# TensorE's order of work in layer 0 of a two-layer graph network: oldest group first, newest group's transposes last

### Which function is being tuned?

```python
# layer 0: h = relu(layernorm(x)); e = edge_attr_64
h = jnp.concatenate([e, x[senders], x[receivers]], axis=-1)
h = jax.nn.relu(h @ We1 + be1)
h = jax.nn.relu(h @ We2 + be2)
e_new = h @ We3 + be3
agg = jax.ops.segment_sum(e_new, receivers, num_segments=N)
# then a three-step network on [x, agg] for each node, added to x
# layer 1
logits = x_u[edge_src] + x_v[edge_dst] + var_c
q = jax.nn.softmax(logits, axis=-1)
...
    agg = jax.ops.segment_sum(q[:, m:m + 1] * x_sep, edge_src, num_segments=num_v)
    y = y + agg @ var_w[m]
```

### Which lines change?

TensorE's body in layer 0 calls the same four steps in the opposite order. Nothing else differs.

```diff
             def body0w(t, j):
+                back(segment_w, t, j, 3)
+                back(layer2_w, t, j, 2)
+                back(layer1_w, t, j, 1)
                 back(turn_w, t, j, 0)
-                back(layer1_w, t, j, 1)
-                back(layer2_w, t, j, 2)
-                back(segment_w, t, j, 3)
```

### Where does the old version spend its time?

The page is one execution under the profiler, slowest core; times in us unless marked ns, Lnnn a source line. Parts: engine busy times, 40 slices in busy tenths (PEclk is TensorE's granted clock), DMA queues, the critical chain, the costliest instruction groups (busy, mean ns, idle before and its releaser), DMA issues.

```text
span 2144.6 us, 51346 instructions
## 1 busy us (share of the span) xinstructions
PE 1575.0 (73%) x9785; PEld 1092.5 (51%) x9785; DVE 1247.5 (58%) x5335; ACT 971.2 (45%) x3005; POOL 1576.4 (74%) x1665
## 2 busy tenths in 40 slices
PE   4798999999999999899945555555555555555555
PEld 3465665565555555566534444444444444444444
DVE  6454443353444444434437777777777777777776
ACT  5343333343333333333325555555555555555553
POOL 6757777777777777767757777777777777777774
PEclk7899998898998998988955555555555555555555
DMA  5544454454444444434433333333333333333332
GB/s 118 110 105 102 101 105 99 88 108 103 98 96 102 101 103 96 106 84 98 99 94 101 102 103 101 101 102 102 102 101 102 103 102 101 100 102 102 101 102 70
DMA packets 374639, 215.24 MB, mean 100 GB/s; under 512 B 305867, under 2 KB 347789, under 8 KB 374556
## 3 DMA queue, kind: packets, MB, share of 16 engines
q0 software_dynamic: 65280, 110.69, 21.6%
q1 hardware_dynamic: 308972, 102.77, 20.6%
q10 hardware_dynamic: 304, 0.83, 0.1%
HBM read 207.27 MB, written 6.80 MB: 100 GB/s over the span
## 4 chain that ended last, share of the span: by engine, by line
POOL 41%; PE 27%; issue 23%; DMA 6%; DVE 1%; ACT 1%; POOLq 1%; SPq 0%; ACTq 0%; DVEq 0%
POOL G L729 32%; POOL X L718 9%; PE bank L1697 6%; PE bank L1676 6%; PE bank L1706 5%; DMA X<-table_src,slot_s 4%; PE bank L1687 3%; PE bank L1716 2%; PE bank L1698 2%; DMA HK<-keys 1%; DMA keys<-no_key_i 0%; PE bank L1735 0%; POOLq L379 0%; PE bank L1773 0%; DMA x<-in_x 0%
## 5 line engine op out<-in xcount | busy, mean ns | idle before, releaser
L729 POOL DMA_INDIRECT G<-table_node_and_list,slot_s x806 | 764.9, 949 | 252.7 <-issue 245.5
L718 POOL DMA_INDIRECT X<-table_src,slot_s x734 | 704.4, 960 | 247.5 <-issue 204.9
L1860 PE MATMUL bank<-Q,G 128*64 128x128 f32 x1614 | 410.7, 427 | 389.7 <-DVE Q L1525 389.7
L1860 PEld LDWEIGHTS bank<-Q,G 128*64 128x64 f32 x1614 | 309.9, 223 | 407.1 <-DVE Q L1525 263.6
L991 ACT ACTIVATE EX<-L,most 128x8 f32<-128x8 f32 x807 | 183.6, 290 | 428.4 <-DVE most L1496 427.2
L1676 PE MATMUL bank<-filler 128*128 128x384 bf16 x1076 | 372.5, 346 | 2.6 <-ACT st_raw L859 2.4
L1278 DVE TENSOR_TENSOR sT<-sT,bank 65x16 f32 x269 | 45.2, 168 | 549.6 <-PE bank L1716 504.3
L899 ACT COPY XT<-bank 128x384 f32<-128x384 f32 x269 | 128.9, 479 | 303.7 <-PE bank L1687 292.9
L1697 PE MATMUL bank<-XT,w_ex 128*64 128x384 f32 x522 | 247.6, 559 | 0.0
L1706 PEld LDWEIGHTS bank<-w,H 65*128 65x128 f32 x1614 | 233.6, 205 | 0.0
L906 ACT ACTIVATE H<-bank 64x384 f32<-64x384 f32 x269 | 130.2, 484 | 209.1 <-PE bank L1698 207.9
(11 more groups left out here) (206 smaller groups left out, 2064.6 us busy)
## 6 DMA issues: line engine op xcount, KB each, us to landing
KBT<-in_dst SPq DMA_DIRECT2D x536, 72.0 KB
HK<-keys SPq DMA_DIRECT2D x269, 96.0 KB
X<-in_edge_attr SPq DMA_DIRECT2D x268, 96.0 KB
G<-table_node_and_list,slot_s POOLq DMA_INDIRECT x806
X<-table_src,slot_s POOLq DMA_INDIRECT x734
BW<-table_dst_parts SPq DMA_DIRECT2D x269, 6.0 KB
UW<-table_logit_src_parts SPq DMA_DIRECT2D x269, 0.8 KB
table_node_and_list<-sm SPq DMA_DIRECT2D x2, 640.0 KB
```

What stands on the lines that cost most here:

```text
L718: pool.indirect_dma_start(X[:, j, q, D:2 * D], None, tA, bass.IndirectOffsetOnAxis(ap=slot_s[:, j, q:q + 1], axis=0)).then_inc(gat_a[0][j] ...
L729: pool.indirect_dma_start(G[:, j, q, :], None, tH, bass.IndirectOffsetOnAxis(ap=slot_s[:, j, q:q + 1], axis=0)).then_inc(g_gather[j], 16)
L1860: last = pe.matmul(bank[2 + j % 2][0:D, 0:WM], G[0:P, j, q, 0:D], Q[:, j % 2, q].rearrange("p m n -> p (m n)"), start=(q == 0), stop=(q == ...
```

### How fast was the old version?

| | before |
|---|---|
| time, median of 3 runs (lowest, highest) | 2136.22 us (2131.94, 2141.85) |
| the profiled execution: its time, its span | 2146.33 us, 2144.6 us |
| TensorE matmul, busy | 1575.0 us (73%) |
| VectorE, busy | 1247.5 us (58%) |
| ScalarE, busy | 971.2 us (45%) |
| GpSimd, busy | 1576.4 us (74%) |
| chain that ended last: GpSimd, TensorE, issue, DMA | 41%, 27%, 23%, 6% |

### What was expected?

Before, TensorE and GpSimd ran nearly level in layer 0; after, a serial stretch through ScalarE sets each group's pace. 269 x (5.7 - 3.83) = 503 us more gives 2640 us, range 2380 to 2980.

### Did it help?

Change in run time: +31.9%.

| | before | after |
|---|---|---|
| time, median | 2139.03 us (4 runs) | 2813.09 us (4 runs, 2807.52 to 2841.28) |
| ratio, 95% interval | | 1.3185 [1.3132, 1.3238] |
| the profiled execution: its time, its span | 2146.33 us, 2144.6 us | 2808.62 us, 2806.9 us |

What follows compares the result with a forecast made beforehand.

Steps and rivals of the forecast that it cites:

- That H2 stands behind the XT copy on ScalarE, and TensorE's next step needs it: Layer 0: the segment product of g-2 needs H2 of g-2, queued on ScalarE behind the XT copy of g.
- A serial stretch of about 1.46 us in each group: Layer 0, ScalarE's four pieces: 1.49 us summed, taken as 1.46; a group 4.5 us at full clock, 6.9 at half.
- the filler ahead of the segment product: TensorE, layer 0: only this filler hides in the serial stretch; 0.25 us taken off at half clock.
- That the idle time brings the half clock: TensorE, layer 0: about 1.2 us idle per group was expected to make full and half clock alternate.
- How often the clock is down: TensorE, layer 0: the two clock levels alternate, at some 5.7 us a group.
- the pace before: Layer 0 before the change: ScalarE served 206 groups in 790 us, 3.83 us each.
- The way to the other side: If ScalarE delivers H2 while TensorE awaits gathers, the shorter pipeline takes 22 us: 2115 us; chance of faster 0.03.

### Why was the prediction right, and where its size was off?

The main cause of the measured slowdown, 2139 to 2813 us, is that TensorE's steps were turned round and ScalarE's were not: in every group the segment product waits for H2, which ScalarE makes only after the XT copy of the newest group. With both turned round the kernel took 2143.88 us. Against the kernel before in the same series of runs (2135.10 us), 219 us of the loss are the wait itself and 459 us the half clock that came with it: with products on constant data in the wait, which hold the clock up, the changed kernel took 2353.80 us in place of 2813.09 us.

**That H2 stands behind the XT copy on ScalarE, and TensorE's next step needs it:** forecast, and shown. The segment products waited 243 us in all for H2, having waited for nothing before. With ScalarE's three steps turned round too, and TensorE's new order kept, the kernel took 2143.88 us, 1.0031 [0.9996, 1.0066] of the kernel before. ScalarE held an H2 step whose input had been ready for 2.8 us (816.69 to 819.48 us) until the XT copy ahead of it had run. The Trainium skill (TensorE: Matmul & The Clock Gate, "Architectural detail: the array is 16× 32×32, not 1× 128×128") calls ScalarE's queue a strict FIFO and lets TensorE pull weight loads ahead of its products; for ScalarE the trace agrees in these 2.8 us.

**A serial stretch of about 1.46 us in each group, from the transposes over ScalarE's four pieces (XT copy, index copy, H1, H2) to the segment product:** right in size. A group takes 4.47 us at full clock (4.5 forecast) and 6.98 us at half clock (6.9 forecast), where TensorE alone needed 3.07 and 5.71 us in the kernel before; that is 1.40 and 1.27 us more. The forecast said that the filler ahead of the segment product hides in the stretch, but took it off at half clock only (1.46 - 0.25 = 1.21 us) and not at full clock. ScalarE's four pieces overlap more than was assumed: the stretch from the end of the transposes to the segment product was 1.33 us.

**That the idle time brings the half clock:** forecast, and shown in two ways. With the idle time filled by products on constant data (seven in place of one) and the stretch unchanged, the granted clock in layer 0 went from 0.62 to 1.00 and the time from 2813.09 to 2353.80 us. With the idle time cut instead, by moving only H2 ahead of the XT copy on ScalarE, the granted clock was 0.99 and the time 2180.43 us (one run). The Trainium skill (TensorE: Matmul & The Clock Gate, "A second HAM failure mode: psum-queue depth-cycling") reports a kernel whose many short idle times between groups of products make the clock swing between its two levels; the trace agrees, with some groups at 4.47 us and others at 6.98 us.

**How often the clock is down:** here the prediction's sum missed. It took 5.7 us as the mean group, which is half of the groups at each level; measured were 6.22 us, which as a mixture of the two levels is (6.22 - 4.47) / (6.98 - 4.47) = 0.70 of the groups at half clock. Counted from copy to copy, 145 of 268 steps took 6.8 to 7.1 us and 55 took 4.3 to 4.6 us; most of the others lay between. That term was too small by 0.52 x 269 = 140 us. On top of it, the pace before was taken as 3.83 us from a stretch that leaves out the faster first groups (3.14 us each from 70 to 168 us), where the mean of layer 0 is 3.75 us, worth another 20 us. Together they are most of the 173 us between the forecast 2640 us and the measured 2813 us. The measured time stayed within the range only because the range had been drawn up to half clock throughout.

**The way to the other side,** 22 us to be had from the shorter pipeline if ScalarE were in time, did not show. With both orders turned round ScalarE was in time, yet GpSimd waited for indices 45.8 us (42.6 us before, of which 22.0 us lay between 170 and 960 us), and the time was the same within its interval. With ScalarE's order matching it, TensorE's turned order cost nothing that shows, and the three gathers of a group, issued 1.25 us apart, set the pace again: TensorE's transposes waited for them 61.6 us (51.4 us before).

What stays open: why more than half of the groups ran at half clock, while others with gaps as long ran at full clock. The runs show that filling or shortening the gap keeps the clock up; they don't show what decides between the two levels from group to group.

### What carries over to other kernels?

In a software pipeline over several engines, plan the order of the steps inside the body for the producing and the consuming engine together: here both orders took the same time (1.0031) where the two engines matched, and the mismatch cost 674 us. When one engine's body is turned round, look for the step that now comes first there, and see what its input stands behind on the other engine. On TensorE look at such a wait twice, once as time and once as clock: here the time itself was 219 us and the clock 459 us. Where a wait can't be taken away, products on constant data in it can pay, as they did here (2813.09 to 2353.80 us).

### What did the runs show of the hardware?

- In the changed kernel TensorE waited for H2 244 times between 80 and 1720 us, 240.0 us in all, up to 1.2 us at a time, and its granted clock was 0.62. With only H2 taken out from behind the XT copy on ScalarE, it waited for H1 instead, 232 times between 80 and 1100 us, 98.8 us in all, up to 0.5 us at a time, and the clock was 0.99. That is higher than in the kernel before (0.92 from 80 to 1060 us), which waited for gathers only 68 times, 49.9 us in all, but up to 1.5 us at a time. Two of those waits, 0.93 and 0.96 us, followed each other, and then the clock fell: the first layer's two products took 0.86 us between them and 1.54 us behind the second. In these runs a short gap in most groups left the clock higher than rarer long ones. The first of the two waits, in the kernel before:

```profile
334.09 0.52 PE L1687 MATMUL bank<-ident,X 128*128 128x128 f32 x3 [0.93 <-DMA X<-table_src,slot_s]
```

- ScalarE's pieces overlap in the trace of the changed kernel: the copy of 0.48 us is followed by the next instruction after 0.37 us, the copy of 0.20 us after 0.10 us. A chain of four came to 1.16 us from first start to last end (818.63 to 819.79 us), where the durations add up to 1.47 us.
